# Attention with column tiles of 32 for the product with V, sums by query halves, and twelve weight slots

**Profiler page.** One profiled execution on the slowest core, in us unless ns is written; L12 is line 12 of the kernel. 1 busy time (PEld: TensorE's weight loads), 2 busy tenths in 40 slices (PEclk: granted clock), 3 DMA queues, 4 the chain that ended last, 5 costly groups with the idle time before them and its releaser, 6 DMA issues.

```text
span 1847.2 us, 32025 instructions; the slowest of 8 cores (1837.3 to 1847.2 us)
## 1 busy us (share of the span) xinstructions
PE 1684.7 (91%) x9418; PEld 775.5 (42%) x9583; DVE 1024.7 (55%) x1891; ACT 1282.4 (69%) x1543; POOL 86.2 (5%) x136
## 2 busy tenths in 40 slices
PE   6999998999999998999998999989998998898875
PEld 3444444443444332344343444543354434332554
DVE  3233336835594548464475553693669356845565
ACT  1465676788788867766656447778877887888543
POOL 2000000010000010001000000000100000000001
PEclk8999999999999999999999999999999999998998
DMA  9621235483423290223112214323442334231544
GB/s 159 143 58 14 62 72 140 115 166 120 132 75 98 75 210 20 79 61 112 52 47 80 69 36 136 99 88 90 114 121 81 95 107 125 63 89 57 162 135 149
DMA packets 92787, 180.36 MB, mean 98 GB/s; under 512 B 9680, under 2 KB 17872, under 8 KB 92624
## 3 DMA queue, kind: packets, MB, share of 16 engines
q1 hardware_dynamic: 66960, 121.67, 22.0%
q0 software_dynamic: 25664, 56.63, 14.8%
HBM read 169.88 MB, written 31.46 MB: 109 GB/s over the span
## 4 chain that ended last, share of the span: by engine, by line
PE 67%; DVE 11%; ACT 9%; issue 9%; DMA 3%; DVEq 0%; POOL 0%; ACTq 0%; SPq 0%; POOLq 0%
PE psg L556 36%; PE pspva L556 11%; PE pspvb L556 9%; PE psa L556 7%; PE psb L556 5%; ACT pb L686 4%; DMA xtb<-xT 2%; DVE sb L873 1%; DMA wsc<-wr 1%; DVE sa L855 1%; ACT sg L716 1%; ACT sg L714 1%; DVE sf L905 1%; DVE xka L883 1%; DVE ta L808 1%
## 5 line engine op out<-in xcount | busy, mean ns | idle before, releaser
L686 ACT ACTIVATE pb<-psa 128x1024 bf16<-128x1024 f32 x512 | 522.3, 1020 | 391.9 <-PE psa L556 385.4
L686 ACT ACTIVATE pb<-psb 128x1024 bf16<-128x1024 f32 x512 | 521.1, 1018 | 0.0
L556 PE MATMUL psg<-xtb,wr 128*128 128x512 bf16 (+1 forms) x1446 | 346.4, 374 | 17.3 <-DVE sf L919 6.4
L556 PE MATMUL pspva<-pb,vtb 128*128 128x512 bf16 x941 | 295.2, 389 | 25.5 <-DVE ta L808 12.3
L556 PE MATMUL pspvb<-pb,vtb 128*128 128x512 bf16 x998 | 303.9, 384 | 1.2 <-issue 0.2
L556 PE MATMUL psa<-qtb,ktb 64*128 64x512 bf16 x1024 | 201.4, 390 | 26.1 <-ACT pb L686 24.5
L556 PEld LDWEIGHTS psg<-xtb,wr 128*128 128x128 bf16 x1472 | 144.1, 99 | 182.2 <-issue 28.7
L556 PE MATMUL psb<-qtb,ktb 64*128 64x512 bf16 x1024 | 197.8, 381 | 21.4 <-ACT pb L686 18.9
L556 PE MATMUL psg<-xra,wr 128*128 128x512 bf16 (+1 forms) x688 | 155.1, 361 | 15.9 <-ACT sg L714 13.8
L556 PEld LDWEIGHTS pspvb<-pb,vtb 128*128 128x128 bf16 x1024 | 100.3, 99 | 126.9 <-issue 11.2
L556 PE MATMUL psg<-xka,wr 128*128 128x256 bf16 (+1 forms) x890 | 131.3, 293 | 9.2 <-DVE xka L886 2.7
(11 more groups left out here) (56 smaller groups left out, 1526.4 us busy)
## 6 DMA issues: line engine op xcount, KB each, us to landing
wr<-wsc SPq DMA_DIRECT2D x408, 256.0 KB, 2.7
y<-xT POOLq DMA_DIRECT2D x32, 512.0 KB, 6.7
wr<-wts POOLq DMA_DIRECT2D x56, 256.0 KB, 5.2
wsc<-wr SPq DMA_DIRECT2D x56, 256.0 KB, 3.9
outT<-y POOLq DMA_DIRECT2D x28, 512.0 KB, 5.2
xtb<-xT POOLq DMA_DIRECT2D x8, 1024.0 KB, 29.7
outT<-y POOLq DMA_DIRECT2D x8, 256.0 KB, 3.4
musb<-mus SPq DMA_DIRECT2D x1, 9.0 KB, 1.8
```

The source lines that it names most:

```text
L556: return pe.matmul(out, lhsT, rhs, start=start, stop=stop, tile_position=tp, skip_group_check=True)
L686: act.activation(PB[:, pb + 1024 * e:pb + 1024 * (e + 1)], SQ[e][:, :], AF.Exp, scale=SCALE).then_inc(exp_done, 1)
```

**Starting point.**

| what | value |
|---|---|
| time, median of 3 | 1849.82 us |
| profiled execution | 1848.75 us, its slowest core's span 1847.2 us |
| TensorE matmuls busy | 1684.7 us (91%), 9418 instructions |
| TensorE weight loads busy | 775.5 us (42%), 9583 instructions |
| VectorE busy | 1024.7 us (55%) |
| ScalarE busy | 1282.4 us (69%) |
| matmuls into `pspva`, `pspvb` (product with V) | 295.2 and 303.9 us busy, 512 blocks |
| TensorE idle before `pspva`, mostly for the copy of `ta` | 25.5 us, of which the copy 12.3 |
| TensorE idle before scores, for Exp | 24.5 and 18.9 us |
| TensorE idle for a weight slot filled from the scratch copy | 4.2 us, once |
| mean granted TensorE clock | 0.979 to 0.985 of full speed |
| DMA traffic | 180.36 MB |

**Task.**

```python
q, k, v = (einsum('bsm,hmd->bhsd', x, kernel[i]) for i in (0, 1, 2))   # 16 heads of 64
attn = softmax(einsum('bhsd,bhtd->bhst', q, k) / (64 * 64 * 16))
out = einsum('bhst,bhtd->bhsd', attn, v)
out = transpose(out, (0, 2, 3, 1)).reshape(b, s, 64 * 16) @ WO
x = layernorm(x + out)
x_prev = shift x by one position
xr, xk = mu_r * x + (1 - mu_r) * x_prev, mu_k * x + (1 - mu_k) * x_prev
x = layernorm(x + sigmoid(xr @ W_r.T) * (relu(xk @ W_k.T) ** 2 @ W_v.T))
```

**Change tried.** The product with V has four column tiles of 32, each with 32 columns of V as stationary operand: two for each head, all into one PSUM bank `PV` (head 0 in partitions 0 to 63, head 1 in 64 to 127). The sums have their own bank `DS`: four column tiles with 32 columns of ones, each over 256 of the 1024 columns of `PB` (a head's half of the queries). A block so has 16 matmuls in place of 4. At `N` VectorE copies one bank, and ScalarE takes Ln and Exp over 128x256 straight from `DS`. The inverse goes to DRAM (`rsc`) from one partition of each tile and comes back spread over the 64 partitions of each head. `NM` is one multiplication. V is stored without ones (`VW` 128), and the ring of weights has 12 slots in place of 6; a reload whose scratch copy isn't stored yet is put off until it is. The estimates of `plan` are changed for `P`, `N` and `NM`.

```diff
--- before.py
+++ after.py
@@ -21,8 +21,8 @@
 NKT = S // 128
 NB = 64
 JB = 8
-NR = 6
-VW = 192
+NR = 12
+VW = 128
 YW = QT + 4
 SCALE = 1.0 / 65536.0
 EPS = 1e-5
@@ -283,7 +283,7 @@
         hp, j = divmod(b, JB)
         if j == 0:
             now["pe"] = max(now["pe"], at.get("pv", 0.0))
-        now["pe"] = max(now["pe"], at["exp", u, b]) + 0.98
+        now["pe"] = max(now["pe"], at["exp", u, b]) + 0.85
         order.append(("P", u, b))
         at["P", u, b] = now["pe"]
         if j == JB - 1:
@@ -292,12 +292,12 @@
             elif u:
                 until(("NM", u - 1, 7))
             order.append(("N", u, hp))
-            at["pv"] = dve(now["pe"], 1.4)
-            at["rec", u, hp] = act(at["pv"], 1.85)
+            at["pv"] = dve(now["pe"], 0.7)
+            at["rec", u, hp] = act(now["pe"], 1.0) + 5.5
             need = [("rec", u, hp)]
             if u:
                 need.append(("WO", u - 1, 7, 1 if u - 1 in SPLIT else FULL))
-            later.append((("NM", u, hp), need, 1.4))
+            later.append((("NM", u, hp), need, 0.7))
 
     order += [("init",)] + [("WARM", i) for i in range(24)]
     for p in range(4):
@@ -659,15 +665,25 @@
                             pe.wait_ge(V_ev, n["V", s, hp // 2, j // 2, 3])
                         pb = ((g - 1) % 2) * 2048
                         heads = n["N", u, hp] - 1
-                        for half, pv in ((0, PVA), (1, PVB)):
-                            if j == 0 and heads:
-                                pe.wait_ge(pvb_ev if half else pva_ev, heads)
-                            for e in range(2):
-                                kt = 2 * j + e
-                                c = (kt * NHP + hp) * VW + 64 * half
-                                last = mm(pv[:, :], VTB[:, c:c + 128],
-                                          PB[:, pb + 1024 * e + 512 * half:pb + 1024 * e + 512 * half + 512],
-                                          kt == 0, kt == NKT - 1)
+                        if j == 0 and heads:
+                            pe.wait_ge(pv_ev, heads)
+
+                        for e in range(2):
+                            kt = 2 * j + e
+                            for c in range(4):
+                                v = (kt * NHP + hp) * VW + 32 * c
+                                w = pb + 1024 * e + 512 * (c // 2)
+                                mm(PV[32 * c:32 * c + 32, :], VTB[:, v:v + 32], PB[:, w:w + 512],
+                                   kt == 0, kt == NKT - 1, tp=(0, 32 * c))
+
+                        if j == 0 and heads:
+                            pe.wait_ge(ds_ev, heads)
+                        for e in range(2):
+                            kt = 2 * j + e
+                            for c in range(4):
+                                w = pb + 1024 * e + 256 * c
+                                last = mm(DS[32 * c:32 * c + 32, 0:256], ONE[:, :], PB[:, w:w + 256],
+                                          kt == 0, kt == NKT - 1, tp=(0, 32 * c))
                         last.then_inc(P_mm, 1)
 
             @block.scalar
@@ -686,16 +702,14 @@
                             act.activation(PB[:, pb + 1024 * e:pb + 1024 * (e + 1)], SQ[e][:, :], AF.Exp,
                                            scale=SCALE).then_inc(exp_done, 1)
                     elif kind == "N":
-                        i = n[tok] % 2
+                        act.wait_ge(P_mm, n["P", tok[1], tok[2] * JB + JB - 1])
                         if n[tok] > 1:
-                            act.wait_ge(norm_done, n[tok] - 1)
-                        act.wait_ge(pva_ev, n[tok])
-                        act.activation(DN[0:64, :], TA[i][64:128, :], AF.Ln)
-                        act.wait_ge(pvb_ev, n[tok])
-                        act.activation(DN[64:128, :], TB[i][0:64, :], AF.Ln).then_inc(a_step, 1)
-                        step += 1
-                        act.wait_ge(a_step, step)
-                        act.activation(DN[:, :], DN[:, :], AF.Exp, scale=-1.0).then_inc(rec_done, 1)
+                            act.wait_ge(rec_done, n[tok] - 1)
+                        act.activation(LD[:, :], DS[:, 0:256], AF.Ln).then_inc(ds_ev, 1)
+                        if n[tok] > 2:
+                            act.wait_ge(rec_out[n[tok] % 2], 16 * ((n[tok] - 1) // 2))
+                        act.wait_ge(ds_ev, n[tok])
+                        act.activation(RC[n[tok] % 2][:, :], LD[:, :], AF.Exp, scale=-1.0).then_inc(rec_done, 1)
                     elif kind == "LN":
                         _, u, w, h = tok
                         c0, c1 = span(h)
@@ -792,9 +806,7 @@
                             dve.wait_ge(const_set, 1)
                         c = ((tb * 4 + tt) * NHP + 2 * q) * VW
                         src = BANK[place[tok]]
-                        dve.tensor_copy(
-                            bass.AP(VTB, c, [[NKT * NHP * VW, 128], [VW, 2], [128, 2], [1, 64]]),
-                            src[:, 0:256].rearrange("p (a b c) -> p a b c", a=2, b=2)).then_inc(V_ev, 1)
+                        dve.tensor_copy(VTB[:, c:c + 256], src[:, 0:256]).then_inc(V_ev, 1)
                     elif kind == "Q":
                         _, u, oc = tok
                         dve.wait_ge(mm_done["Q"], n[tok])
@@ -805,16 +817,17 @@
                         _, u, hp = tok
                         i = n[tok] % 2
                         dve.wait_ge(P_mm, n["P", u, hp * JB + JB - 1])
-                        dve.tensor_copy(TA[i][:, :], PVA[:, :]).then_inc(pva_ev, 1)
-                        dve.tensor_copy(TB[i][:, :], PVB[:, :]).then_inc(pvb_ev, 1)
+                        if n[tok] > 2:
+                            dve.wait_ge(norm_done, n[tok] - 2)
+                        dve.tensor_copy(TA[i][:, :], PV[:, :]).then_inc(pv_ev, 1)
                     elif kind == "NM":
                         _, u, hp = tok
-                        i = n["N", u, hp] % 2
-                        dve.wait_ge(rec_done, n["N", u, hp])
+                        g = n["N", u, hp]
+                        dve.wait_ge(dn_in[g % 2], 16 * ((g + 1) // 2))
+                        dve.wait_ge(pv_ev, g)
                         if u:
                             dve.wait_ge(mm_done["WO"], n["WO", u - 1, 7, 1 if u - 1 in SPLIT else FULL])
-                        dve.tensor_tensor(ABA[0:64, hp * QT:(hp + 1) * QT], TA[i][0:64, :], DN[0:64, :], ALU.mult)
-                        dve.tensor_tensor(ABA[64:128, hp * QT:(hp + 1) * QT], TB[i][64:128, :], DN[64:128, :],
+                        dve.tensor_tensor(ABA[:, hp * QT:(hp + 1) * QT], TA[g % 2][:, :], DN[g % 2][:, :],
                                           ALU.mult).then_inc(norm_done, 1)
                     elif kind == "WO":
                         _, u, oc, h = tok
@@ -941,18 +954,54 @@
                                  WR[:, slot * 1024:(slot + 1) * 1024]).then_inc(wsc_out[slot], 16)
                     stored[key[:2]] = (slot, 16 * from_input[key])
 
-                stored = {}
+                def put(u, hp):
+
+                    g = n["N", u, hp]
+                    sp.wait_ge(rec_done, g)
+                    if g > 2:
+                        sp.wait_ge(dn_in[g % 2], 16 * ((g - 1) // 2))
+                    sp.dma_start(rsc[g % 2, :, :], bass.AP(RC[g % 2], 0, [[32 * 256, 4], [1, 256]])).then_inc(
+                        rec_out[g % 2], 16)
+
+                def spread(u, hp):
+
+                    g = n["N", u, hp]
+                    sp.wait_ge(rec_out[g % 2], 16 * ((g + 1) // 2))
+                    if g > 2:
+                        sp.wait_ge(norm_done, g - 2)
+                    sp.dma_start(DN[g % 2][:, :], bass.AP(rsc, (g % 2) * 1024, [[512, 2], [0, 64], [1, 512]])).then_inc(
+                        dn_in[g % 2], 16)
+
+                def reload(key):
+                    slot, value = stored[key[:2]]
+                    sp.wait_ge(wsc_out[slot], value)
+                    load(key)
+
+                stored, held, early = {}, [], []
+                taken = set()
                 sp.dma_start(MUS[:, :], mus[:, :]).then_inc(mus_in, 16)
                 for tok in order:
+                    if tok[0] == "N":
+                        held.append((tok[1], tok[2]))
+                    elif held and (tok[0] == "S" or tok == ("NM",) + held[0]):
+                        if held[0] not in taken:
+                            put(*held[0])
+                            taken.add(held[0])
+                        if tok[0] == "NM" or tok[2] % JB == 2:
+                            spread(*held.pop(0))
                     if tok[0] == "mm" and tok[2] == 0:
                         for key in begins.get(tok[1], []):
                             if loads[key][3]:
                                 keep(key)
+                                for again in [x for x in early if x[:2] == key[:2]]:
+                                    early.remove(again)
+                                    reload(again)
```

(26 more changed lines are left out.)

**After the run.** Slower: a run takes 5.9% more time than it did.

The kernel after takes 1957.01 us (median of 4 runs, 1954.01 to 1963.38) against 1849.82 us: a ratio of 1.059, with a 95% interval of 1.0554 to 1.0625. It is 107 us slower. The prediction had been 1,804 us, faster. Some runs of any of these kernels fall into a slow state, in which the cores of one die or of both show a lower clock; they are left out of every time here, which is the median of the other runs.

A forecast was written before the change was run, and what follows sets the result against it. The prediction took TensorE to bound the kernel, busy 1,684.7 of 1,847.2 us. It summed 1849.8 - 61 + 11 + 5 - 9 = 1796, added 8 us for slower issue, and forecast 1,804 us, range 1,765 to 1,880.

The forecast's parts named there:

- The product: The 512 products with V: each falls from 0.87 to 0.75 us with four column tiles side by side, saving 61 us.
- The price of a change of tiling: On TensorE, 0.11 us read as left over beyond full passes of 213 ns; each product pays one more.
- The strongest way to the other side: Product's sixteen matmuls and weight loads limited by issue or loading: 0.96 us each, ending near 1,905 us; slower overall 0.26.
- Six more weights ahead of the second x tile: At the start, six further weights of 0.25 MB go ahead of that tile through busy DMA engines, costing 9 to 12 us.
- one wait for a slot: In the ring of weights, the extra slots can remove one wait of 4.2 us.
- The inverse makes two transfers: At the end, the inverse makes two transfers before the last output projection can start, costing 5 us.
- The sum: Whole kernel: 1849.8 - 61 + 11 + 5 - 9 = 1796, plus 8 us for sums issued not quite fast enough: 1,804 us.
- the end term: Before the last output projection: 5 us added for the inverse's two transfers.
- the shorter waits: Less copying and multiplying on VectorE and less Ln and Exp on ScalarE give back perhaps 5 us of waits.

**Why the prediction was wrong.**

The main cause of the 107 us is the transfer that spreads the inverse of the sums over the partitions. Its source is written with a first dimension of 2, which puts its 256 KB on 2 of the 16 DMA engines; it lands 7.9 us after its issue in the median, VectorE stands before it for 290 us in its fixed order, and TensorE waits behind VectorE. Written as two transfers, each with a first dimension of 64, each half lands in 3.1 us, and the kernel takes 1848.0 us in place of 1957.0. The Trainium skill states this rule on its page "DMA: Bandwidth & Descriptors", in the section "Why a DMA increments its semaphore by 16 and not by 1": the number of engines is the largest up to 16 that divides the slowest dimension (of more than one element) of both access patterns. The runs agree: 14 small packets fewer for each transfer with a first dimension of 2 than with 128, and 109 us or more between kernels that differ in that dimension, whatever the addresses.

Point by point:

- **The product: 0.75 us in place of 0.87, 61 us in all.** Right. It takes 0.76 to 0.77 us where TensorE is fed, some 54 us in 512 blocks. With the product alone (inverse left out, six weight slots) the kernel took 1794.5 us, 54 us under the kernel before beside it, though its end was 16 us longer; up to the last product it was 74 us ahead (1641.8 against 1715.9 us at VectorE's last copy into `ta`). The 20 us that are more than the product's own fit TensorE's waits, which up to there fell from 119 to 88 us in sum; the prediction had put 5 us for this.
- **The price of a change of tiling, 0.11 us.** Right: the sums take 0.33 us, 0.21 for two passes of 107 ns and the rest for the change. The Trainium skill, "TensorEngine Tiling (Array Packing)", section "Key Properties", says that changing the mode drains the engine, without a price; the 0.11 us of this trace fits it.
- **The strongest way to the other side: sixteen matmuls limited by issue or loading, 1,905 us.** This didn't happen. Eight matmuls of 256 columns with eight weight loads are followed after 0.33 us, or 0.22 us without the change of tiling, so a pair went every 27 ns, not every 53. The time did end on the other side, even beyond 1,905 us, by a way that the prediction hadn't named.
- **Six more weights ahead of the second x tile: 9 to 12 us.** Right for the tile: its first matmul moved from 35.3 to 47.2 us. As a whole and without transfers, twelve slots cost 19 us against six, where 11 less 4 (one wait for a slot) had been put. With the slow transfers they cost 37 us, which was not foreseen.
- **The inverse makes two transfers: 5 us, at the end only.** This is the step that failed. The prediction priced the transfers only before the last output projection and put nothing, without giving a reason, for the 63 other places. But VectorE takes its work in one order, and the plan, which fixes that order, had taken the inverse to be there 5.5 us after the end of ScalarE's work, while 9 us at the least and 13 in the median went by before the multiplication. Telling the plan 12 us, with the transfers untouched, took the kernel to 1878.9 us. Leaving the transfers out took it to 1813.3 us: they cost 144 us, of which 113 are the waiting (the kernel with transfers that nobody waits for took 1843.9 us) and 31 their presence in the queues. Even at the end the term was too small: the stretch behind the last product grew by 19 us, and by 16 without any transfer. There the plan had put 154 filler matmuls in place of 103, 11 us more at 213 ns each, and VectorE waited 12 to 13 us for a reload of `y` that the kernel before never waited for.
- **The sum.** With the end term at 16 us, the other terms as they were put, and nothing for the transfers, one comes to 1850 - 61 + 11 + 16 - 9 + 8 = 1815 us; the kernel without transfers took 1813.3. That it meets so closely is partly luck: the slots cost 12 us more than was put, and the shorter waits gave back more than the 5. Of the error of 153 us, 144 are the transfers, and most of the rest is the longer end.

The prediction didn't ask how long the spread would take, though the diff showed its access pattern and the page of before had a transfer of the same 256 KB (a weight) landing in 2.7 us. That would have been too short by 5 us, and it should still have been held against the 5.5 us of the plan, which has to cover two transfers in a row, with 1.7 us or more between the first issue and the second.

Both mends, the later place in the plan and the transfer on 16 engines, act on the same wait, so their 78 and 109 us can't be added; a kernel with both was not run. Even with the transfer on 16 engines 35 us remain over the kernel without transfers.

**What to carry to other kernels.**

When a value goes through DRAM on its way from one engine to another, ask at every place, not only at the end, what stands behind its reader in that engine's order; where the order is fixed ahead of time, the latency that the plan assumes is a cost by itself (one number, 5.5 or 12 us, was worth 78 us here). Look at the first dimension of both sides of such a transfer: 2 in place of 64 cost 109 us here. And hold a saving of a tenth of a microsecond in a loop against the waits that the same change adds around it: 54 us were won here, and some 160 lost.

**What the runs showed of the hardware.**

- A transfer of 256 KB from SyncE's queue with a source of [2, 64, 512] elements lands 7.9 us after its issue in the median, 8.1 us where the rows are all different; with [128, 512] different rows it lands in 3.1 us, and so does each of two transfers of 128 KB that read the same 2 KB 64 times. The small packets differ by 14 for each transfer, and it raises its semaphore three times with a first dimension of 2, 16 times with 64 or 128.
- Four column tiles of 32 with full 128 rows and different moving data run side by side at no visible loss: eight matmuls of 512 columns in 0.44 us, eight of 256 in 0.33 us with a change of tiling (0.11 us) in it.
- A pause of TensorE cost more than its length: after 10.72 us of waiting the granted clock was 0.50, and six matmuls of 512 columns took 2.72 us, where at 213 ns each they would have taken 1.3. The mean granted clock of the cores went roughly with TensorE's waits in sum: 0.983 to 0.988 at 114 us (the product alone), 0.975 to 0.982 at 130 (no transfers), 0.979 to 0.985 at 140 (the kernel before), 0.948 to 0.955 at 270 (the kernel after).
